# Pair loads issued at the head of each step, on the waits of their slot's own readers

## The edit

`load_ahead` waits for four semaphores in place of one. The old one, `x1_done`, is signalled by VectorE when the first layer's sum of the pair is made. The new ones are signalled by the instructions that read the slot: the residual (`xb`), the use of adj (`alpha`), that of the transposed adj (`edge_w`) and that of the transposed x (`h0T_raw`). The call moves to the head of the queue's step, and its lag goes from 0 to -1: step i now loads pair i+5 into the slot of pair i+1, where it loaded pair i+4 into the slot of pair i. Number and size of the transfers, the four slots and their layout stay as they are.

```diff
             def load_ahead(s, k):
                 if s.on(k - SLOTS) and s.past(k):
-                    sp.wait_ge(x1_done, s.n(k))
+                    sp.wait_ge(xb_done, s.n(k))
+                    sp.wait_ge(alpha_done, s.n(k))
+                    sp.wait_ge(edge_w_done, s.n(k))
+                    sp.wait_ge(h0T_raw_done, s.n(k))
                     load_pair(s.slot(k, SLOTS), s.i - k + SLOTS)
...
             def step(s):
+                load_ahead(s, -1)
                 norm0_rows_by_dram(s, -3)
                 late_ahead(s, 0)
-                load_ahead(s, 0)
                 store(s, 3)
```

## The program it belongs to

```python
h = relu(layernorm(x));  x = x + L0(h, adj)  # attention-weighted diffusion, 3 hops
h = relu(layernorm(x));  x = x + L1(h, adj)  # two hypergraph convolutions, H = adj != 0
h = relu(layernorm(x));  x = x + L2(h, adj)  # w = softmax_nodes(sum(q k^T * adj)); w * v
h = relu(layernorm(x));  x = x + L3(h, adj)  # relu([x, adj x / deg] W^T)

# L0, per graph
Xw = X @ Wv + bv
e = leaky_relu(sj[None, :] + si[:, None] + ab)    # sj, si: Xw times the halves of aw
alpha = A * exp(e);  T = alpha / (alpha.sum(-1) + 1e-12)
H = sum_k (T^k X) @ Wk[k] + bk[k];  return relu(H)
```

## The kernel as it stood

| | before |
|---|---|
| median of the runs | 1593.44 us |
| profiled execution | 1592.0 us |
| its span in the profile | 1590.1 us |
| granted TensorE clock, mean | 0.988 |
| busy PE / DVE / ACT / POOL | 1484.3 / 1287.1 / 1011.7 / 1041.5 us |
| share of the span | 93 / 81 / 64 / 65% |
| load of a pair (768 KB), median from issue to landing | 6.0 us |
| the same load in the chain that ended last | 21% |

### Profiler output for the unedited kernel

One profiled execution on the slowest core, in us unless ns is written; L12 is line 12 of the kernel. 1 busy time (PEld: TensorE's weight loads), 2 busy tenths in 40 slices (PEclk: granted clock), 3 DMA queues, 4 the chain that ended last, 5 costly groups with the idle time before them and its releaser, 6 DMA issues.

```text
span 1590.1 us, 33581 instructions
## 1 busy us (share of the span) xinstructions
PE 1484.3 (93%) x10932; PEld 1407.9 (89%) x10932; DVE 1287.1 (81%) x4243; ACT 1011.7 (64%) x2569; POOL 1041.5 (65%) x1868
## 2 busy tenths in 40 slices
PE   5799999999999999999999999999999999999986
PEld 5789989989999989989999998999899998999985
DVE  3788888878888888888888887888888888888862
ACT  2467667667666666666666765766666766766662
POOL 3557667667667667766766766766766766766741
PEclk8999999999999999999999999999999999999997
DMA  5122122112122112212212212212212212211100
GB/s 189 38 60 74 38 74 74 45 67 74 46 66 74 58 54 74 69 43 74 70 42 74 74 38 74 74 38 74 74 38 74 74 43 68 74 47 65 41 14 14
DMA packets 48237, 98.38 MB, mean 62 GB/s; under 512 B 13632, under 2 KB 22208, under 8 KB 48064
## 3 DMA queue, kind: packets, MB, share of 16 engines
q1 hardware_dynamic: 48064, 96.24, 19.3%
HBM read 79.31 MB, written 16.91 MB: 61 GB/s over the span
## 4 chain that ended last, share of the span: by engine, by line
PE 35%; DMA 22%; DVE 17%; POOL 14%; issue 8%; SPq 3%; ACT 1%; POOLq 0%; ACTq 0%
DMA pair_in<-in_pairs 21%; PE psum L383 8%; PE psum L385 7%; PE psum L384 7%; POOL h0T_raw L1490 6%; POOL h0T_pre L1485 6%; DVE stats L1076 4%; DVE r_pre L1223 4%; PE psum L506 3%; PE psum L541 3%; DVE x L1248 3%; DVE moments L1084 2%; PE psum L449 2%; PE psum L575 2%; SPq L319 2%
## 5 line engine op out<-in xcount | busy, mean ns | idle before, releaser
L383 PE MATMUL psum<-wk_hi,h0T_hi 128*128 128x256 f32 (+1 forms) x768 | 232.6, 303 | 16.0 <-DVE h0T_lo L1152 12.4
L1445 POOL TENSOR_TENSOR var_eps<-moments,eps_ln 128x2 f32<-128x2 f32 x256 | 71.0, 277 | 257.7 <-DVE moments L1084 257.7
L384 PE MATMUL psum<-wk_lo,h0T_hi 128*128 128x256 f32 (+1 forms) x768 | 216.9, 282 | 0.0
L385 PE MATMUL psum<-wk_hi,h0T_lo 128*128 128x256 f32 (+1 forms) x768 | 216.0, 281 | 0.0
L383 PEld LDWEIGHTS psum<-wk_hi,h0T_hi 128*128 128x128 f32 x768 | 145.5, 189 | 24.8 <-DVE h0T_lo L1152 13.2
L383 PE MATMUL psum<-w_hi,h3T_hi 128*128 128x256 f32 x512 | 152.7, 298 | 7.1 <-DVE zb_lo L989 4.2
L1519 POOL TENSOR_TENSOR trans<-alpha,row_inv 128x256 f32<-128x256 f32 x64 | 39.2, 613 | 181.8 <-DVE row_inv L1183 181.8
L708 ACT ACTIVATE gm<-psum 128x256 f32<-128x256 f32 x64 | 24.6, 384 | 207.1 <-DVE node_inv L1133 207.1
L383 PE MATMUL psum<-w_hi,rT_hi 128*128 128x256 f32 x512 | 155.3, 303 | 0.0
L845 ACT ACTIVATE r_dev<-r,r_nmean 128x512 f32<-128x512 f32 x128 | 91.5, 717 | 94.1 <-POOL r_nmean L1495 94.1
L385 PE MATMUL psum<-w_hi,h3T_lo 128*128 128x256 f32 x512 | 146.5, 286 | 0.0
(11 more groups left out here) (161 smaller groups left out, 5626.3 us busy)
## 6 DMA issues: line engine op xcount, KB each, us to landing
pair_in<-in_pairs SPq DMA_DIRECT2D x63, 768.0 KB, 6.0
norm_rows<-norm_dram SPq DMA_DIRECT2D x64, 256.0 KB, 4.2
out_x<-x SPq DMA_DIRECT2D x64, 256.0 KB, 6.1
aT_late<-in_pairs SPq DMA_DIRECT2D x64, 128.0 KB, 4.3
x<-in_w SPq DMA_DIRECT2D x2, 512.0 KB, 9.5
norm_dram<-norm_cols SPq DMA_DIRECT2D x64, 2.0 KB, 1.4
pair_in<-in_pairs SPq DMA_DIRECT2D x1, 512.0 KB, 4.9
wk_f<-in_wk SPq DMA_DIRECT2D x1, 512.0 KB, 5.5
```

The costliest lines, as they stand in the source:

```text
L383: pe.matmul(dst, lh, rh, start=first, stop=False)
L384: pe.matmul(dst, lh, rl, start=False, stop=False)
L385: last = pe.matmul(dst, ll, rh, start=False, stop=n == len(terms) - 1)
L1445: pool.tensor_tensor(var_eps[layer][:], moments[layer][:, :, 1], eps_ln[:], ALU.add)\
```

## Timing with the edit

The edit saved 4.8% of the run time.

The kernel after takes 1515.32 us (median of four runs, 1513.64 to 1516.89), against 1591.22 us for the kernel before (median of four, 1587.44 to 1597.62). The ratio is 0.9518, with a 95% interval of 0.9498 to 0.9538. The profiled execution took 1514.88 us, and its span is 1513.1 us, 77.0 us less than before.

What follows compares the result with a forecast made beforehand. The prediction took a loop through the late load to bound the kernel before, and TensorE after the change. It counted 54 of TensorE's 58.8 us wait as gain: 1593 - 54 = 1539 us, range 1524 to 1566 us.

Steps and rivals of the forecast that it cites:

- what closed the step: Steady state: pair's load issued late, at 813.51 us; VectorE waits 1.49 us at the statistics, then TensorE 0.56 us at weight transposes.
- the queue holds nothing else up: Queue's step: the four new semaphores cause no delay, since the norm factors' write leaves only at 829.72 us, 5 us after alpha.
- TensorE bounds the step: Steady state: once VectorE's 117.4 us of waits are gone, TensorE sets the step and gives back 58.8 us at most.
- the term of the sum: TensorE's recorded 58.8 us wait at the weight transposes, the most it can give back; 54 us counted as gain.
- a discount that was not due: Counts 54 of TensorE's 58.8 us, because VectorE has other short waits and a few of TensorE's will grow.
- four steps of 23.15 us: Steady state before the change: TensorE busy 87.39 of 92.60 us, about 1.3 us open per step; VectorE busy 76.99 us.

## Review

### Why the prediction failed on the size of the gain

**Right: what closed the step.** The forecast said that the pair's load, issued behind the norm rows, held up VectorE's statistics and through them TensorE's weight transposes. This is the main cause of the gain, and it is shown: with the load's call moved to the head of the queue's step and nothing else changed, the kernel took 1514.60 us, as against 1588.11 us for the kernel before beside it on the same chip and 1515.32 us for the whole change. With the load left at its old place but issued a whole step earlier it took 1518.35 us, although the load still needed 5.7 us to land. VectorE's wait for loads went from 117.4 us to 4.2 us in the whole change, and TensorE's wait for VectorE's operand from 58.8 us to nothing.

**Right: the queue holds nothing else up, and TensorE bounds the step.** The forecast said that the new waits at the head would be over before the norm factors are written. In the kernel after, a load goes out at 783.85 us and the next write of the factors at 789.27 us. TensorE is busy 199.97 us of the 200 us from 700 to 900 us.

**Wrong: the term of the sum.** The forecast took the 58.8 us of recorded idle time as the most that TensorE could give back, counted 54 of them, and came to 1539 us with a lower bound of 1524 us. The kernel took 1515.32 us, 75.9 us less than the 1591.22 us before. Recorded idle time was not the most that TensorE could give back: each stop that was measured start to start cost more than the idle time recorded for it, and two things make up most of the rest.

First, a fixed price per stop that stands in the records as busy time. These are the matmuls around one stop of the kernel before.

```profile
819.46 0.28 PE L384 MATMUL psum<-wk_lo,h0T_hi 128*128 128x258 f32 x1
819.58 0.28 PE L385 MATMUL psum<-wk_hi,h0T_lo 128*128 128x258 f32 x1
...
820.60 0.37 PE L383 MATMUL psum<-w_hi,rT_hi 128*128 128x256 f32 x1
```

In flow the matmuls start 0.12 us apart, though each is recorded with 0.28 us. From the last product ahead of the stop to the first product behind the transposes it takes 820.60 - 819.58 = 1.02 us; in the kernel after, the same two starts are 779.80 and 780.06 us, 0.26 us apart. The stop cost 0.76 us, and 0.56 us of it is recorded as idle time: 0.20 us are hidden. Stops of 1.27, 1.29 and 2.20 us hide 0.21 us each. Over the 56 stops that makes an estimate of 11 us. The Trainium skill, page "Perfetto Trace Analysis", section "Identifying the Most-Contended Engine", says that TensorE's busy share is not a good measure of how close a kernel is to its limit (the roofline), because the instructions are pipelined. The trace agrees that it is a poor measure: the same 10932 matmuls are busy 1484.3 us before and 1466.5 us after. Of these 17.8 us, by these estimates, some 11 are the hidden price, and some 5 are the clock's, as follows.

Second, the clock. Some long stops of the kernel before were followed by a stretch at a granted clock of 0.50, the lower of TensorE's two levels (1.2 of 2.4 GHz). Here are one such stop and windows of 2 us around it (length, busy us of TensorE, its weight loads, VectorE, ScalarE and GpSimd, then granted clock, DMA share, GB/s). The last line is a window of 20 us around another stop, of 2.27 us, which ended at 1153.34 us.

```profile
324.30 0.43 PE L575 MATMUL psum<-ident,w 128*128 128x128 f32 x2 [2.20 <-DVE qk_junk L1269]
...
320.00:322.00 2.00, 2.00 (x16) 1.90 (x16) 0.00 (x0) 2.00 (x5) 1.92 (x4) 1.00 0.63 246
322.00:324.00 2.00, 0.10 (x1) 0.00 (x0) 1.01 (x6) 0.16 (x1) 1.03 (x3) 1.00 0.04 14
324.00:326.00 2.00, 1.70 (x12) 1.70 (x13) 1.72 (x9) 1.33 (x6) 1.85 (x3) 0.86 0.00 0
326.00:328.00 2.00, 2.00 (x12) 2.00 (x11) 1.21 (x4) 1.26 (x6) 0.00 (x0) 0.50 0.00 0
328.00:330.00 2.00, 2.00 (x15) 2.00 (x15) 1.06 (x5) 0.78 (x2) 0.00 (x0) 0.79 0.00 0
...
1140.00:1160.00 20.00, 17.73 (x136) 17.00 (x134) 15.76 (x55) 11.68 (x30) 13.19 (x19) 1.00 0.26 74
```

In the first place TensorE stands still for 2.20 us, and the granted clock then reads 0.86, 0.50 and 0.79: (0.14 + 0.50 + 0.21) x 2 us = 1.7 us lost. Between 40 us and the drain, the kernel before has three such dips, 5.1 us together: this one, one behind a stop of 1.93 us that ended at 962.48 us, and one near 72 us, in the pipeline's fill, behind a stop of 1.39 us on another operand; that the load brought the last one about is not shown. The kernel after has none. The length of a stop alone does not decide it: of the five stops of 1.9 us and more at the transposes, the other three, the longest of 2.27 us among them, were followed by no dip. What decides it stays open.

**The sum, tried on three kernels.** Recorded wait at the transposes, plus 0.20 us for each of 56 stops, plus 1.7 us for each dip of the clock, against the span above that of the kernel after (1513.1 us):

| kernel | wait | stops | dips | sum | measured |
|---|---|---|---|---|---|
| before (span 1590.1 us) | 58.8 | 11.2 | 5.1 | 75.1 | 77.0 |
| new waits alone (1579.7 us) | 52.5 | 11.2 | 1.7 | 65.4 | 66.6 |
| load ahead of the second load only (1601.5 us) | 73.1 | 11.2 | 1.7 | 86.0 | 88.4 |

The sum falls short by 1.2 to 2.4 us in the three. The split between the three terms is worked out from the traces; no run took one of them away alone.

**Wrong: a discount that was not due.** The forecast left 4.8 of the 58.8 us for other waits of TensorE that would grow. None did by more than 1 us: the largest, for the transposed input, went from 12.4 to 13.3 us.

**A reading that was off, outside the sum.** The forecast took 92.60 us of the kernel before for four steps of 23.15 us. The loads there are issued at 718.28, 741.36, 765.34, 789.95 and 813.51 us, so four steps took 95.23 us, 23.81 us each; 23.15 us is the length of the one step behind them. TensorE is recorded busy for 90.02 of the 95.23 us, so its idle time of 1.30 us per step stands. VectorE's work per step is 19.9 us instead of 19.2. Four steps of the kernel after take 22.30 us each (loads from 694.67 to 783.85 us): 1.51 us less, which is the idle time and the hidden 0.20 us together, in a stretch without a dip of the clock.

### What to carry to other kernels

A load in a queue that issues in program order can be held by the wait ahead of it and not by its own semaphore; read where the queue stands before loosening the semaphore that the load waits on. Here the line's place was worth 4.7% (ratio 0.9531 with the place alone), and four finer waits in the old place nothing that could be measured. The recorded idle time of the engine that bounds the kernel was a lower bound of what its stops cost here: compare start to start around a stop with the same two starts where it does not happen, and look at the granted clock behind the stops.

### What the hardware showed that was not expected

An earlier issue did not make the load earlier. Moved one line up, ahead of the second load of adj, and issued 0.36 us behind the norm rows instead of 0.85 us, the 768 KB took 6.7 us to land instead of 6.0, the rows 5.1 instead of 4.2 and the second load of adj 6.5 instead of 4.3, and the kernel took 1604.21 us instead of 1588.11. Away from the burst, at the head of the step, the load took 4.2 us.

A stop of 2.20 us was followed by a granted clock of 0.50 (1.2 GHz), about 1 us after work had begun again, while a stop of 2.27 us in the same execution was not. With the new waits alone, a stop of 2.26 us was followed by a dip and one of 2.38 us was not. With the stops gone, the clock stayed at 1.00 through the steady state. The kernel before ran from 1583.11 us (mean granted clock 0.992) to 1595.40 us (0.985) in 13 runs, the kernel after from 1513.64 us (0.993) to 1516.89 us (0.990) in four; that the dips make the spread was not tested.
